# One phase per layer for weights, node maps and clearing in a four-layer graph network

## The edit

Weights' loads, node map and clearing of a layer become one phase. The tiles are unrolled, with two buffers each for the transposed nodes and the two accumulators; the copy of a tile ahead of its transpose is gone. `lin_b` holds only its two 32x32 blocks, and its product writes 64 columns of the accumulator where it wrote 320. Clears are issued ahead of the table, which is stored in five parts. In layers 1 to 3, eight products of the identity with 384 columns of nodes are issued on PE before the wait for the weights (`hold_rate`). Layer 0, whose weights keep their phase, has no such products. Layer 3 multiplies the three vector components in one product with a block-diagonal matrix, and zeroes two tables of a fifth each instead of one whole table.

```diff
-def clear_phase(nc, m): ...
-def conv_weights_phase(nc, m, w, sc_scale, mid_scale, angle_scale): ...
-def update_weights_phase(nc, m, io): ...
-def update_clear_phase(nc, m): ...
-def attention_clear_phase(nc, m, io): ...
+def clear_table(sp, table, fill, sem):
+    flat = table.rearrange("r f -> (r f)").rearrange("(p x) -> p x", p=P)
+    starts = range(0, flat.shape[1], NT * D)
+    for a in starts:
+        b = min(a + NT * D, flat.shape[1])
+        sp.dma_start(flat[:, a:b], fill[:, 0:b - a]).then_inc(sem, 16)
+    return len(starts)
+
+LB = 5
+STEP = NT // LB
+
+def hold_rate(nc, spare, ident, rows):
+    for _ in range(8):
+        nc.tensor.matmul(spare[:, 0:3 * D], ident, rows[:, 0:3, :].rearrange("p t f -> p (t f)"), start=True, stop=True)
+
 def node_linear_phase(...):
+            @block.sync
+            def _(sp):
+                if loads:
+                    sp.wait_ge(s["zeroed"], 1)
+                    for n, (to, what) in enumerate(loads):
+                        sp.dma_start(to, what).then_inc(s["first_loaded"] if n < n_first else s["loaded"], 16)
+                cleared = 0
+                for where, fill in clears:
+                    if fill is None:
+                        sp.wait_ge(s["low_ready"], 1)
+                    cleared += clear_table(sp, where, m.zero if fill is not None else low, s["cleared"])
+                for n in range(LB):
+                    a = slice(n * STEP, (n + 1) * STEP)
+                    sp.wait_ge(s["done"], 2 * STEP * (n + 1))
+                    sp.dma_start(table.rearrange("(p t) f -> p t f", t=NT)[:, a, :], f[:, a, :]).then_inc(stored[n], 16)
...
             @block.scalar
             def _(act):
-                with act.Fori(0, NT) as t:
-                    act.wait_ge(s["turned"], 2 * t + 2)
-                    nc.scalar.copy(x1[:], source[:, bass.ds(t, 1), :].rearrange("p o f -> p (o f)")).then_inc(s["x_copied"], 1)
...
+                turned(0)
+                turned(1)
+                if loads:
+                    act.wait_ge(s["first_loaded"], 16 * n_first)
+                    for to, c in first:
+                        last = nc.scalar.mul(to, to, c)
+                    last.then_inc(s["first_scaled"], 1)
+                for t in range(2, NT):
+                    turned(t)
...
             @block.tensor
             def _(pe):
-                with pe.Fori(0, NT) as t:
...
-                    nc.tensor.matmul(po[:, 0:2 * width], xT[0:V, P:2 * P], m.lin_b[:], start=False,
-                                     stop=True).then_inc(s["mapped"], 1)
+                turn(0)
+                if loads:
+                    turn(1)
+                    hold_rate(nc, po[0], m.ident[:], source)
+                for t in range(NT):
+                    if t + 1 < NT and (t or not loads):
+                        turn(t + 1)
+                    pe.wait_ge(s["turned_copied"], t + 1)
+                    if t == 0 and loads:
+                        pe.wait_ge(s["first_scaled"], 1)
+                    if t >= 2:
+                        pe.wait_ge(s["done"], 2 * (t - 1))
+                    to = po[t % 2][:, 0:2 * width]
+                    nc.tensor.matmul(to, xT[t % 2][:, 0:P], m.lin_a[:], start=True, stop=False)
+                    nc.tensor.matmul(to.rearrange("p (j f) -> p j f", j=2)[:, :, P:D], xT[t % 2][0:V, P:2 * P],
+                                     m.lin_b[:].rearrange("p (j f) -> p j f", j=2), start=False, stop=True
+                                     ).then_inc(s["mapped"], 1)
...
 def conv_layer(...):
-        m.lin_a, m.lin_b = sb("lin_a", [P, 2 * D]), sb("lin_b", [V, 2 * D])
+        m.lin_a, m.lin_b = sb("lin_a", [P, 2 * D]), sb("lin_b", [V, 2 * V])
-        conv_weights_phase(nc, m, w, sc_scale, mid_scale, angle_scale)
-        node_linear_phase(nc, m, m.x, m.attr, D, m.table)
-        clear_phase(nc, m)
+        loads, n_first = conv_weight_loads(m, w)
+        first, rest = conv_weight_scales(m, w, sc_scale, mid_scale, angle_scale)
+        node_linear_phase(nc, m, m.x, D, m.table, None, loads, n_first, first, rest, [(m.mids, m.zero)], m.attr)
...
 def update_tables_phase(...):
-        tables, x1, xT = sb("tables", [P, NT, NY, D]), sb("x", [P, D]), sb("xT", [S, 4 * P])
+        ms, mv = sb("ms", [S, D]), sb("mv", [DV, 3 * P])
+        tables = [sb(f"tables{b}", [P, STEP, NY, D]) for b in range(2)]
+        xT = [sb(f"xT{b}", [DV, 2 * P]) for b in range(2)]
...
+                for t in range(TPC):
+                    sp.dma_start(m.by_src[t][0:NP, :].rearrange("(p t) f -> p (t f)", t=NT), m.zero[:]).then_inc(s["cleared"], 16)
+                    sp.dma_start(m.by_src[t][NP:NP + P, :], m.zero[:, 0:D]).then_inc(s["cleared"], 16)
+                rows = m.sums.rearrange("(p t k) f -> p t (k f)", p=P, k=NY)
+                for n in range(LB):
+                    sp.wait_ge(s["kept"], 7 * STEP * (n + 1))
+                    sp.dma_start(rows[:, n * STEP:(n + 1) * STEP, :],
+                                 tables[n % 2][:].rearrange("p t k f -> p t (k f)")).then_inc(stored[n], 16)
...
+                turn(0)
+                turn(1)
+                hold_rate(nc, p_s[0], m.ident[:], m.x)
...
+                    nc.tensor.matmul(p_s[t % 2][:, 0:D], xT[t % 2][0:S, 0:P], ms[:], start=True, stop=True)
+                    nc.tensor.matmul(p_v[t % 2][:, 0:3 * P], xT[t % 2][:, P:2 * P], mv[:], start=True, stop=True
+                                     ).then_inc(s["mapped"], 1)
```

More of the change, by code:

```diff
@@ L411, in edge_phase @@
     phase_end(nc, m)
[L415 to L456, removed]
@@ new lines, with conv_weight_loads @@
+LB = 5
+STEP = NT // LB
+def conv_weight_loads(m, w):
+    loads = []
+    for j, (ws, wv) in enumerate([(w.sc_s, w.sc_v), (w.lin_s, w.lin_v)]):
+        loads += [(m.lin_a[0:S, j * D:j * D + S], ws),
+                  (m.lin_a[S:S + V, j * D + S:j * D + S + V], wv),
+                  (m.lin_a[S + V:P, j * D + S + V:j * D + P], wv),
+                  (m.lin_b[:, j * V:(j + 1) * V], wv)]
+    n_first = len(loads)
+    loads += [(m.fc1[0:w.K, :], w.fc1), (m.out_s[:, 0:S], w.out_s), (m.out_v[:], w.out_v)]
+    for a, b, to in ((0, S, 0), (2 * S, 2 * S + V, S), (S, 2 * S, MID), (2 * S + V, 192, MID + S)):
+        loads.append((m.fc2[:, to:to + b - a], w.fc2[:, a:b]))
+    if w.angle is not None:
+        loads.append((m.out_s[:, S:S + 1], w.angle))
+    return loads, n_first
@@ new lines, in conv_weight_scales @@
+def conv_weight_scales(m, w, sc_scale, mid_scale, angle_scale):
+    first = []
+    for j, c in enumerate([sc_scale, 1.0]):
+        first += [(m.lin_a[0:S, j * D:(j + 1) * D], c * S ** -0.5), (m.lin_a[S:P, j * D:(j + 1) * D], c * V ** -0.5),
+                  (m.lin_b[:, j * V:(j + 1) * V], c * V ** -0.5)]
+    rest = [(m.fc2[:], S ** -0.5)]
+    for (a, b), c in zip([(0, S), (S, S + 1)], [mid_scale] + ([angle_scale] if w.angle is not None else [])):
+        rest += [(m.out_s[0:S, a:b], c), (m.out_s[S:96, a:b], c * 3 ** -0.5)]
+    rest.append((m.out_v[:], mid_scale))
+    return first, rest
@@ new lines, in hold_rate, with node_linear_phase, _ @@
+def hold_rate(nc, spare, ident, rows):
+    for _ in range(8):
+        nc.tensor.matmul(spare[:, 0:3 * D], ident, rows[:, 0:3, :].rearrange("p t f -> p (t f)"), start=True, stop=True)
+def node_linear_phase(nc, m, source, width, table, own_table=None, loads=(), n_first=0, first=(), rest=(), clears=(),
+                      attr=None):
+    s = names(m, "zeroed first_loaded loaded first_scaled turned turned_copied mapped done cleared low_ready "
+                 "store0 store1 store2 store3 store4")
+    stored = [s[f"store{n}"] for n in range(LB)]
+    with ExitStack() as ctx:
+        sb = lambda name, shape: ctx.enter_context(nc.sbuf_tensor(m.tag + "nl_" + name, shape, F32))
+        ps = lambda name: ctx.enter_context(nc.psum_tensor(m.tag + "nl_" + name, [P, 512], F32))
+        xT, f = [sb(f"xT{b}", [P, 2 * P]) for b in range(2)], sb("f", [P, NT, width])
+        low = sb("low", [P, NT * D]) if any(fill is None for _, fill in clears) else None
+        pT, po = [ps(f"pT{b}") for b in range(2)], [ps(f"po{b}") for b in range(2)]
+        with nc.Block() as block:
+            @block.sync
[13 more added lines that the diff above has]
+                    sp.dma_start(table.rearrange("(p t) f -> p t f", t=NT)[:, a, :], f[:, a, :]).then_inc(stored[n], 16)
+                    if own_table is not None:
+                        sp.dma_start(own_table.rearrange("(p t) f -> p t f", t=NT)[:, a, :], m.own[:, a, :]
+                                     ).then_inc(stored[n], 16)
+                for n in range(LB):
+                    sp.wait_ge(stored[n], 32 if own_table is not None else 16)
+                if cleared:
+                    sp.wait_ge(s["cleared"], 16 * cleared)
+            @block.gpsimd
+            def _(pool):
+                if loads:
+                    nc.gpsimd.memset(m.lin_a[:], 0.0).then_inc(s["zeroed"], 1)
+                if low is not None:
```

(121 more changed lines are left out.)

183 lines of the change are left out of this document (28 added, 155 removed).

## What the kernel has to compute

```python
# node maps: before any edge is looked at
sc_s, sc_v = _fctp(xs, xv, node_attr, sc_w0, sc_w1)     # "own": stays with the node
f_s, f_v   = _fctp(xs, xv, node_attr, lin1_w0, lin1_w1) # table that the edges gather from
# edges
gs = f_s[edge_src]; gv = f_v[edge_src]
...
mid = jax.ops.segment_sum(edge_feat, edge_dst, num_segments=N)
...
return jnp.cos(angle) * scfeat + jnp.sin(angle) * conv
```

## The kernel as it stood

| | before |
|---|---|
| median of 3 runs | 8258.15 us (8246.17 to 8281.54) |
| profiled execution, its own time | 8260.95 us |
| span of the profile | 8259.2 us |
| PE busy | 6473.1 us (78%) |
| DVE busy | 5283.1 us (64%) |
| POOL busy | 4200.9 us (51%) |
| ACT busy | 2913.8 us (35%) |
| mean granted clock of TensorE | 0.822 |
| moved by DMA | 629.70 MB, mean 76 GB/s |

### Its profile

How to read it: one execution, slowest core, us unless ns; L and a number is a source line. 1 busy time by engine, 2 the same in 40 slices (tenths; PEclk the granted TensorE clock), 3 DMA queues, 4 the chain that set the end, 5 groups by cost and what they waited for, 6 DMA issues and landing times. The chain is left out here.

```text
span 8259.2 us, 127662 instructions
## 1 busy us (share of the span) xinstructions
PE 6473.1 (78%) x33231; PEld 4779.9 (58%) x33231; DVE 5283.1 (64%) x11101; ACT 2913.8 (35%) x8245; POOL 4200.9 (51%) x3585
## 2 busy tenths in 40 slices
PE   5599999999958759999976999995555555548887
PEld 1488888888847625555552555554344444446776
DVE  2599999999963436666642666663343444438988
ACT  1366666666613314444422444442111111112222
POOL 0345444445442107777721777772188888880000
PEclk9999999999968859999965999996566666666766
DMA  0333333333327613333311333332366666650000
GB/s 35 122 84 85 86 85 84 86 85 86 87 71 198 189 43 67 68 68 68 68 50 53 71 71 71 71 71 52 117 88 88 89 88 88 89 78 15 11 10 15
DMA packets 525354, 629.70 MB, mean 76 GB/s; under 512 B 142514, under 2 KB 423834, under 8 KB 515410
## 3 DMA queue, kind: packets, MB, share of 16 engines
q0 software_dynamic: 256400, 324.13, 22.6%
q1 hardware_dynamic: 268738, 303.37, 12.1%
HBM read 411.09 MB, written 216.07 MB: 76 GB/s over the span
## 5 line engine op out<-in xcount | busy, mean ns | idle before, releaser
L305 POOL DMA_INDIRECT L_e_xj<-table,L_e_src_cols x1568 | 1597.4, 1019 | 977.0 <-ACT L_e_src_cols L245 526.1
L892 POOL DMA_INDIRECT by_src<-L_e_message,L_e_index x784 | 1242.6, 1585 | 409.6 <-DVE L_e_index L945 170.9
L406 PE MATMUL L_e_acc<-L_e_feat,L_e_onehot 128*128 128x384 f32 x3136 | 1215.5, 534 | 101.8 <-DVE L_e_feat L367 96.5
L956 PE MATMUL L_e_mixed<-L_e_same,L_e_weighted 128*120 128x128 f32 x1568 | 390.8, 428 | 734.7 <-DVE L_e_weighted L929 734.7
L406 PEld LDWEIGHTS L_e_acc<-L_e_feat,L_e_onehot 128*128 128x128 f32 x3136 | 607.2, 204 | 551.8 <-issue 268.3
L1563 POOL DMA_INDIRECT L_ae_xj<-src_ext,L_ae_src_cols x784 | 767.7, 979 | 241.1 <-issue 240.8
L956 PEld LDWEIGHTS L_e_mixed<-L_e_same,L_e_weighted 128*120 128x120 f32 x1568 | 331.3, 306 | 804.3 <-DVE L_e_weighted L929 804.3
L383 PEld LDWEIGHTS L_e_wgt<-L_cl_fc,L_e_hidden 64*128 64x128 f32 x3136 | 502.2, 188 | 321.6 <-issue 318.4
L1559 POOL DMA_INDIRECT L_ae_dst_win<-dst_ext,L_ae_win x196 | 217.3, 1109 | 798.4 <-DMA L_ae_scal<-in_a 652.6
L383 PE MATMUL L_e_wgt<-L_cl_fc,L_e_hidden 64*128 64x192 f32 x3136 | 618.6, 338 | 0.0
L1888 PEld LDWEIGHTS L_ae_ps_val<-L_al_val_v,L_ae_xT 128*128 128x128 f32 x4704 | 615.5, 194 | 0.0
(11 more groups left out here) (358 smaller groups left out, 14543.5 us busy)
## 6 DMA issues: line engine op xcount, KB each, us to landing
slots<-L_ae_stage SPq DMA_DIRECT2D x196, 320.0 KB, 3.0
L_ag_raw<-slots SPq DMA_DIRECT2D x49, 1280.0 KB
L_e_src_row<-in_src_rows SPq DMA_DIRECT2D x196, 256.0 KB, 3.6
L_e_xj<-table,L_e_src_cols POOLq DMA_INDIRECT x1568
L_e_window<-sums SPq DMA_DIRECT2D x196, 75.0 KB, 2.2
L_ae_xj<-src_ext,L_ae_src_cols POOLq DMA_INDIRECT x784
by_src<-L_e_message,L_e_index POOLq DMA_INDIRECT x784, 3.5
sums<-L_ut_tables SPq DMA_DIRECT2D x1, 10000.0 KB, 25.2
```

The lines of the kernel that those rows point to most:

```text
L305: nc.gpsimd.indirect_dma_start(out=xj[b][:, t, :], out_offset=None, in_=table, in_offset=IndirectOffsetOnAxis(ap=src_cols[b][:, t:t + 1], ...
L406: mm = nc.tensor.matmul(acc[b2][:, 0:4 * MID], onehot[j % 2][:, t, :], feat[j % 2][:, t, :, :].rearrange("p k c -> p (k c)"), start=(j % G ...
L892: nc.gpsimd.indirect_dma_start(out=m.by_src[t], out_offset=IndirectOffsetOnAxis(ap=index[b][:, t:t + 1], axis=0), in_=message[b][:, t, :], ...
L956: mm = nc.tensor.matmul(mixed_ps[b % 2][0:KW, t * P:(t + 1) * P], weighted[b % 2][:, t, :, :].rearrange("p n k -> p (n k)"), same[b % 2][: ...
```

## Expected

Only the four layer preparations, 642 us, were to change; there engines wait for one another and for transfers. Saving 419 us at full clock gave 7840, 317 at half clock 7941; likeliest 7860 us, range 7800 to 7950.

## Measured

| | before | after |
|---|---|---|
| median, side by side | 8269.85 us (8246.17 to 8281.99, 4 runs) | 7899.52 us (7887.19 to 7912.55, 4 runs) |
| profiled execution, its own time | 8260.95 us | 7887.19 us |
| span of the profile | 8259.2 us | 7885.1 us |
| PE / DVE / POOL / ACT busy | 6473.1 / 5283.1 / 4200.9 / 2913.8 us | 6322.5 / 5275.8 / 4214.3 / 2873.6 us |
| mean granted clock of TensorE | 0.822 | 0.830 |

A forecast was written before the change was run, and what follows sets the result against it.

The forecast's parts named there:

- a rise to gain: Layer 0's preparation: its PE time per column is that of layers 1 and 2; 55 us, or 76 without the rise.
- its serial store: Layer 3's preparation: the 10 MB store of 25.2 us goes; with clearing and memset gone, about 72 us, or 95.
- 642 - 223 = 419 us saved in the preparations: All four preparations at full clock: 642 us before, 419 saved, kernel at 7840; at half clock 317 saved, 7941.
- The strongest way to end slower: Edge loops lose 6% of their 7600 us while preparations save 400, giving 8310 us; chance of slower 0.02.
- its own sum of 7840: Whole kernel at full clock: 419 us saved in the four preparations gives 7840 us.

## Review

### Why the prediction was right in its sum and wrong about layer 3

The main cause of the gain: the four preparations of a layer went from 638.5 to 225.6 us, above all because the tiles of their node maps follow each other faster, in layers 1 and 2 every 1.27 us instead of 3.99, and because the clearing goes on under them. With one buffer of each kind in place of two, 140.8 us of the 412.9 came back; with the clearing in phases of its own behind the tiles, 58.2 us came back in layers 0 to 2.

Layer 1 alone lost 92.9 us. 68 of them are the 2.72 us that each of 25 tiles lost: 0.63 is TensorE's wait for the copies and 1.03 the full clock, and both were lost again with one buffer; the other 1.06 stayed saved even so, at half clock as before, mostly by the second product (0.68 us where it took 1.43). The clearing is 14.7 us by the run that put it behind the tiles again, and the first product came 9.3 us into the preparation where it came at 16.7, which makes 7.4. In layers 0 and 3 the shares of the smaller products, the copy left out, the merged phases and the store in fifths were not taken apart.

1. *Each convolution layer falls to 48 us at full clock, 77 at half.* Right, at full clock: 45.1 and 44.5 us. The tile was forecast at 1.25 us and took 1.27. The clearing was forecast to vanish under the tiles, and did: put behind them again, it cost 14.7 and 14.4 us in these layers.

2. *The identity products cost 0 to 4 us, unbroken work raises the clock and the denser loop keeps it.* The cost was right: the first real product came 9.3 us into layer 1's preparation with them and 7.6 without. The eight products have 480 columns each, not 384, and took 8.5 us together. In layers 1 and 2 they only raise the clock sooner: without them these layers took 48.2 and 47.1 us, 3 more, as the loop of unbroken tiles went from 0.50 to 1.00 by itself, in layer 1 some 18 us into the preparation. In layer 3 they decide it: without them its tiles stayed at 0.50 to the end. That the denser loop keeps it held in layers 1 and 2 where PE does not wait: with one buffer, and a wait of 0.56 us in each tile, it fell back to 0.50 some 5.5 us behind the identity products in layer 1, 12 us in layer 2, and stayed there, 2.93 us a tile. The Trainium skill ("TensorE: Matmul & The Clock Gate", "What's actually happening") says that half rate is the resting state, which activity lifts; the two levels in these rows agree. The rise agrees in layers 1 and 2, but not in layer 3 without the products, where PE was busy 26.78 of 27.00 us at 0.50.

3. *Layer 0: 55 us, since it too has a rise to gain although its row reads 1.00 (the mean clock shown for this stretch before the change).* The direction was right, the size too cautious: 46.1 us. Before the change its products of 448 columns took 1.86 us; in the changed kernel they shrank from that to 0.92 within 6 us, without identity products. So it had run at half clock, and that 1.00 was no granted clock: the trace has no clock record before 306.9 us. The 16.9 MB of clears and stores lay under the tiles, at 363 GB/s, but for the last fifth, which ended some 5 us behind the last product.

4. *Layer 3: 72 us at full clock, since it loses its serial store, its clearing and most of a memset.* This step failed, as nothing in it stands for a wait on the queue: it took 89.9. The serial store and the clear phase went, but the prediction added up what leaves and did not ask in which order the queue would work. The clears, 8 MB, were issued ahead of the first fifth of the table, so that fifth was stored only behind them; with two buffers the third fifth waits for it, 18.1 us. In that stop TensorE's clock fell to 0.50, and the remaining tiles took 2.84 us each instead of 1.53. With five buffers, so that nothing waits for a store, the clock stayed at 1.00 and the preparation took 64.2 us; with two buffers but the clears issued last, the wait was 0.8 us and it took 78.7, clears included. Both edits take away the same wait in different ways, and that is what makes it the cause. With it gone and five buffers the transfers set the end: 16 us of stores behind the last tile.

5. *642 - 223 = 419 us saved in the preparations.* Of the 642 us 226.5 were left where 223 were forecast, but this is luck, as errors cancelled: layers 0 to 2 took 15 us less than forecast, layer 3 18 more.

6. *The strongest way to end slower: untouched edge loops start from another clock state and lose 6%.* The place was right, the size was not, and the clock was the smaller part of it. Layer 0's edge loop gave back 29.1 us, 1.1%. About 20 are a longer stand of VectorE at the loop's edge, 2.47 us per turn instead of 1.40; the loop's instructions are unchanged, only their place in the stream is other. Five kernels that left that place as the change made it, the changed one among them, had the long stand; two that moved it, by 225 and by 4 instructions, had the short one back. With the shift by four, and with as little half clock as before (34 us in a stretch of 1750 us of the loop), the loop took 2683.0 us, against 2683.3 before the change and 2712.4 after it. The rest goes with time at half clock, 58 us of such a stretch in the changed kernel instead of 34; with the shift by 225 instructions that was 109, and the loop did not get shorter, at 2723.7 us. Why the clock falls there in some turns is open. So are the 13.4 us of layer 3's last loop: its node update ran at a mean clock of 0.66 where it had 0.70, and it took 2323 to 2346 us in all these kernels with no order that fits an edit.

So the time ended 40 us above the forecast of 7860. About 12 of them are the kernel before, whose median beside it was 8269.85 us, where the forecast started from 8258.15, and 3.5 are the preparations. The rest is nearly all the loops: they gave back some 40 us in the profile, where the forecast of 7860, against its own sum of 7840, had kept back 20.

### What to carry to other kernels

When clears, loads and stores move into one queue, ask which transfer a buffer waits for and what has been issued ahead of it: bulk work that nobody waits for goes behind the first store, or there must be buffers enough to outlast it. A stop in TensorE's work can be paid twice, as it was here: 18.1 us of wait, and 1.3 us more at half clock for each tile that followed. So count those tiles. And a change in the number of an engine's instructions ahead of a hardware loop can change that loop, here by a microsecond per turn of VectorE's; read the stand at its edge before a difference of half a per cent is put down to the change itself.

### What the runs showed of the hardware that was not expected

- A copy of 128x196 on VectorE, 0.26 us alone, took 7.24 us beside 6.80 us of memsets on GpSimd and 17.36 us beside 16.92. Each time it ended 0.1 us behind the last of them: it is blocked, not slowed. The Trainium skill ("SBUF — State Buffer", "Who interferes with whom") says that copies on VectorE can take the port pair that they share with GpSimd, and that one of the two then blocks fully; these lengths agree with that.
- The stand of an engine where a hardware loop jumps back took 1.40 or 2.47 us for the same instructions, by their place in the stream. The Trainium skill ("Runtime: NRT & Kernel Launch", "Instruction fetch mechanics") says that instructions are fetched in blocks of 256, and that a taken branch whose target is not in the current window forces a fetch, a stall. The stands agree with that, though no run here shows the fetch itself.
- Layer 3's tiles stayed at half clock even almost without a gap: PE was busy 36.02 of 38.20 us behind the stop, and 26.78 of 27.00 us with no identity products ahead, at 0.50 throughout. The same tiles, entered at full clock and not stopped, stayed at 1.00 for 37.4 us, and the tiles of layers 0 to 2 rose by themselves. So a busy PE in the profile did not tell whether the clock would come back, and why these two loops differ is open.
